# A causal triangle added by one product of 128 rows with the identity instead of two products of 64 rows

### What does this kernel compute?

```python
h = _layernorm(x, axis=-1) * (1 + ca) + sa
qkv = h @ w_qkv.T + b_qkv
q, k, v = jnp.split(qkv, 3, axis=2)           # then 16 heads of 8 columns each
att = jnp.einsum('bhqd,bhkd->bhqk', q, k) / np.sqrt(HD)
causal = jnp.tril(jnp.ones((s, s), dtype=bool))
att = jnp.where(causal[None, None], att, -jnp.inf)
att = jax.nn.softmax(att, axis=-1)
y = jnp.einsum('bhqk,bhkd->bhqd', att, v)
```

### What does the change do?

The triangle was added by two products per block and head, each with 64 rows (the head's own half of the partitions) and 64 key columns, from two constants, `mask_q` and `mask_k`. Now it is added by one product of 128 rows and 128 columns: the identity times `later_keys`, which holds -1e30 where the key comes after the query. The constants that are no longer needed are not built.

```diff
@@ -158,8 +158,7 @@
         bo_row = sb("bo_row", [P, D])
         identf = sb("identf", [P, P])
         identb = sb("identb", [P, P], BF16)
-        mask_q = sb("mask_q", [P, 2, 2, P], BF16)
-        mask_k = sb("mask_k", [P, 2, 2, 64], BF16)
+        later_keys = sb("later_keys", [P, P], BF16)
         before = sb("before", [P, P], BF16)
         onesb = sb("onesb", [P, P], BF16)
         stats = sb("stats", [P, BT, 6])
@@ -513,37 +512,20 @@
             nc.gpsimd.memset(mhalf[:], -0.5).then_inc(consts_ready, 1)
             for m in (identf, identb):
                 nc.gpsimd.memset(m[:], 0.0).then_inc(consts_ready, 1)
-            nc.gpsimd.memset(mask_q[:], 0.0).then_inc(consts_ready, 1)
-            nc.gpsimd.memset(mask_k[:], NEG).then_inc(consts_ready, 1)
+            nc.gpsimd.memset(later_keys[:], NEG).then_inc(consts_ready, 1)
             nc.gpsimd.memset(before[:], 1.0).then_inc(consts_ready, 1)
             nc.gpsimd.memset(onesb[:], 1.0).then_inc(consts_ready, 1)
-            pool.wait_ge(consts_ready, 7)
+            pool.wait_ge(consts_ready, 6)
             for m in (identf, identb):
                 nc.gpsimd.affine_select(out=m[:], in_=m[:], compare_op=ALU.not_equal, fill=1.0, base=0,
                                         pattern=[[-1, P]], channel_multiplier=1).then_inc(consts_ready, 1)
 
-            for e in range(2):
-
-
-                nc.gpsimd.affine_select(out=mask_q[:, e, 0, :], in_=mask_q[:, e, 0, :], compare_op=ALU.not_equal,
-                                        fill=1.0, base=-64 * e, pattern=[[-1, P]], channel_multiplier=1
-                                        ).then_inc(consts_ready, 1)
-                nc.gpsimd.affine_select(out=mask_q[:, e, 1, :], in_=mask_q[:, e, 1, :], compare_op=ALU.not_equal,
-                                        fill=1.0, base=63 - 64 * e, pattern=[[-1, P]], channel_multiplier=1
-                                        ).then_inc(consts_ready, 1)
-                nc.gpsimd.affine_select(out=mask_k[:, e, 0, :], in_=mask_k[:, e, 0, :], compare_op=ALU.is_gt,
-                                        fill=0.0, base=64 * e, pattern=[[1, 64]], channel_multiplier=-1
-                                        ).then_inc(consts_ready, 1)
-                nc.gpsimd.affine_select(out=mask_k[:, e, 1, :], in_=mask_k[:, e, 1, :], compare_op=ALU.is_ge,
-                                        fill=0.0, base=64 * e, pattern=[[1, 64]], channel_multiplier=-1
-                                        ).then_inc(consts_ready, 1)
+            nc.gpsimd.affine_select(out=later_keys[:], in_=later_keys[:], compare_op=ALU.is_gt, fill=0.0, base=0,
+                                    pattern=[[1, P]], channel_multiplier=-1).then_inc(consts_ready, 1)
 
             nc.gpsimd.affine_select(out=before[:], in_=before[:], compare_op=ALU.is_gt, fill=0.0, base=0,
                                     pattern=[[1, P]], channel_multiplier=-1).then_inc(consts_ready, 1)
-            for e in range(2):
-                pool.wait_ge(consts_ready, 18 + e)
-                nc.gpsimd.memset(mask_q[64 * e:64 * e + 1, e, 1, 0:64], 1.0).then_inc(consts_ready, 1)
-            pool.wait_ge(consts_ready, 20)
+            pool.wait_ge(consts_ready, 10)
 
             def deviation(b):
 
@@ -823,7 +805,7 @@
             for b in range(NB):
                 nc.tensor.matmul(psum[:, b, :], scb[:, b, :], wmod_s[:, 2 * D:6 * D],
                                  start=True, stop=True).then_inc(modrow_mm, 1)
-            pe.wait_ge(consts_ready, 20)
+            pe.wait_ge(consts_ready, 10)
             pe.wait_ge(w_in, 96)
             pe.wait_ge(modrow_copied, 2 * NB)
 
@@ -872,11 +854,8 @@
 
                 i, k0, w, col, _ = QUNITS[u % len(QUNITS)][j]
                 if k0 + w == (i + 1) * P:
-                    r = slice(64 * e, 64 * e + 64)
-                    for k in range(2):
-                        o = psum[:, QB[u % 2] + e, col + w - P + 64 * k:col + w - P + 64 * k + 64]
-                        mm = nc.tensor.matmul(o, mask_q[r, e, k, :], mask_k[r, e, k, :],
-                                              start=False, stop=k == 1, skip_group_check=True)
+                    o = psum[:, QB[u % 2] + e, col + w - P:col + w]
+                    mm = nc.tensor.matmul(o, identb[:], later_keys[:], start=False, stop=True, skip_group_check=True)
                 return mm
 
             def query_rest(buf, u, e, mm):
```

### Where does the old version spend its time?

How to read it: one execution, slowest core, us unless ns; L and a number is a source line. 1 busy time by engine, 2 the same in 40 slices (tenths; PEclk the granted TensorE clock), 3 DMA queues, 4 the chain that set the end, 5 groups by cost and what they waited for, 6 DMA issues and landing times.

```text
span 840.2 us, 15861 instructions
## 1 busy us (share of the span) xinstructions
PE 685.5 (82%) x5892; PEld 396.0 (47%) x5892; DVE 545.9 (65%) x1040; ACT 462.0 (55%) x935; POOL 396.0 (47%) x434
## 2 busy tenths in 40 slices
PE   5767999998998798898798998852069999999980
PEld 3433344333443333443333433232059998888870
DVE  6679999998987898987878886235033334343322
ACT  5930778777675477675567677620034444444420
POOL 6650322212461372452462453644705776786772
PEclk9976999999996699998699999955569999999995
DMA  5244255334110220220220000000143444553236
GB/s 138 76 146 155 79 102 103 74 66 71 39 40 3 70 76 11 78 77 3 77 70 9 2 3 27 32 20 25 51 121 68 66 80 96 97 100 39 26 32 212
DMA packets 61000, 55.86 MB, mean 66 GB/s; under 512 B 7040, under 2 KB 50560, under 8 KB 60928
## 3 DMA queue, kind: packets, MB, share of 16 engines
q1 hardware_dynamic: 47360, 45.40, 19.7%
q0 software_dynamic: 13568, 9.51, 8.3%
HBM read 29.19 MB, written 25.31 MB: 65 GB/s over the span
## 4 chain that ended last, share of the span: by engine, by line
PE 54%; DVE 17%; ACT 10%; issue 8%; POOL 5%; DMA 4%; SPq 1%; POOLq 0%; ACTq 0%; DVEq 0%
PE psum L922 14%; PE psum L1154 13%; DVE mx L1499 9%; PE psum L1178 9%; PE psum L908 7%; ACT prob_all L1316 6%; POOL slot_rows L677 3%; PE psum L868 3%; PE psum L939 2%; PE psum L878 1%; PE psum L1148 1%; PE psum L968 1%; DMA k_parts<-early 1%; ACT osb L1290 1%; ACT ys L1378 1%
## 5 line engine op out<-in xcount | busy, mean ns | idle before, releaser
L1316 ACT ACTIVATE prob_all<-psum 128x512 f32<-128x512 f32 x576 | 309.5, 602 | 146.5 <-PE psum L908 144.6
L1499 DVE TENSOR_REDUCE mx<-psum 128x2 f32<-128x1024 f32 (+3 forms) x384 | 345.6, 951 | 50.1 <-PE psum L878 32.4
L908 PE MATMUL psum<-stack 51*128 51x512 bf16 (+3 forms) x768 | 201.3, 343 | 23.9 <-ACT prob_all L1316 10.7
L692 POOL TENSOR_SCALAR_AFFINE_SELECT prob_all<-prob_all 128x512 f32<-128x512 f32 x128 | 79.3, 638 | 264.8 <-ACT prob_all L1316 264.7
L868 PE MATMUL psum<-stack 48*128 48x512 bf16 (+3 forms) x768 | 177.7, 355 | 24.1 <-DVE mx L1499 19.3
L922 PE MATMUL psum<-prob_all,vst 128*32 128x512 f32 (+3 forms) x1536 | 166.5, 532 | 2.6 <-POOL prob_all L692 1.9
L794 POOL DMA_INDIRECT sums<-ys,dest_of x80 | 124.7, 1558 | 78.5 <-ACT ys L1378 44.8
L908 PEld LDWEIGHTS psum<-stack 51*128 51x128 bf16 x768 | 56.0, 96 | 150.3 <-ACT prob_all L1316 67.5
L1872 DVE TENSOR_TENSOR hid<-psum,hT 128x512 f32<-128x512 f32 (+1 forms) x96 | 57.1, 602 | 99.9 <-ACT hT L1371 74.8
L878 PE MATMUL psum<-mask_k,mask_q 64*128 64x64 bf16 x1024 | 93.5, 199 | 0.0
L878 PEld LDWEIGHTS psum<-mask_k,mask_q 64*128 64x128 bf16 x1024 | 74.1, 102 | 16.4 <-issue 5.2
(11 more groups left out here) (179 smaller groups left out, 688.1 us busy)
## 6 DMA issues: line engine op xcount, KB each, us to landing
slot_rows<-fill SPq DMA_DIRECT2D x4, 1300.0 KB, 11.8
vals<-slot_rows SPq DMA_DIRECT2D x8, 650.0 KB, 6.2
stack<-q_parts SPq DMA_DIRECT2D x32, 96.0 KB
stack<-k_parts SPq DMA_DIRECT2D x32, 96.0 KB
xs<-x SPq DMA_DIRECT2D x4, 512.0 KB, 6.3
stack<-q_parts SPq DMA_DIRECT2D x32, 64.0 KB
stack<-k_parts SPq DMA_DIRECT2D x32, 64.0 KB
sums<-xs SPq DMA_DIRECT2D x4, 512.0 KB, 4.6
```

The source lines that it names most:

```text
L692: ins = nc.gpsimd.affine_select(out=v, in_=v, compare_op=ALU.is_ge, fill=0.0, base=0, pattern=[[0, GH], [1, P]], channel_multiplier=-1)
L908: return nc.tensor.matmul(psum[:, bank, col:col + w], kst[buf][r, hp, kb * P:kb * P + P], qst[buf][r, hp, qc * 512 + q0:qc * 512 + q0 + w] ...
L1316: nc.scalar.activation(probs[(m + kind) % NP][:, h, :], psum[:, bank_of(mix, m, s), :], ACT.Exp, scale=SCALE).then_inc(exped, 1)
L1499: ins = nc.vector.tensor_reduce(mx[:, part, :, hp, i], psum[:, QB[u % 2]:QB[u % 2] + 2, col:col + w], AX.X, ALU.max)
```

### How fast was the old version?

| | |
|---|---|
| median of 3 runs | 849.26 us (848.67 to 850.09) |
| profiled execution | 841.97 us, span 840.2 us |
| TensorE products busy | 685.5 us (82%), 5,892 instructions |
| TensorE weight loads busy | 396.0 us (47%), 5,892 instructions |
| VectorE busy | 545.9 us (65%), 1,040 instructions |
| ScalarE busy | 462.0 us (55%), 935 instructions |
| GpSimd busy | 396.0 us (47%), 434 instructions |
| query products, L868 | 177.7 us busy, 768, mean 355 ns; each one's weight load 96 ns |
| triangles, L878 | 93.5 us busy, 1,024, mean 199 ns; each one's weight load 102 ns |
| maxima, L1499 | 345.6 us busy, 384, mean 951 ns |
| chain that ended last | TensorE 54%, VectorE 17%, ScalarE 10%, issue 8% |

### What was expected?

The prediction took TensorE's order of work to set much of attention's pace, with no engine full. 160 masked units at 0.24 us add 38 us, about half hides, 18 us reach the end: 866 us, range 848 to 884.

### Faster or slower?

The kernel now needs 15.4% more time.

The changed kernel takes 978.85 us (median of 10 runs, 973.49 to 990.88) against 848.46 us for the kernel before, measured beside it: ratio 1.1541, 95% interval 1.1494 to 1.1588, slower by 15%. The profiled execution took 983.0 us, span 981.3 us, 141 us more than the span before.

What follows compares the result with a forecast made beforehand.

Steps and rivals of the forecast that it cites:

- Who sets the pace: In attention, about 57 to 513 us, no engine is full; TensorE's order of work sets much of the pace.
- That the two heads' streams overlap in the kernel before and a product of 128 rows ends that: In masked units, head streams on separate row halves overlap, 0.45 us; a 128 row product holds both halves, nearly single file.
- The price of a masked unit: In attention, 0.2 us more from nearly single file plus 0.05 us for a key product; 0.24 us in each of 160 units.
- The key product that could no longer start before the last triangle: In a masked unit, a key product now starting before the last triangle (309.66) can't any more: 0.05 us more.
- That half hides: Of 38 us added to TensorE's order, about half hides in waits for other engines; 18 us reach the end.
- The constants on GpSimd worth nothing: Constants GpSimd no longer builds save nothing, as it waits 4.20 us right after them for VectorE.
- The way to the other side: Triangles bound by loads and dispatch; 1,024 fewer TensorE instructions give back 0.03 us per triangle, half visible: 841 us; faster 0.12.

### Why was the prediction wrong?

The main cause of the 130 us (978.85 us instead of 848.46): a product of 128 rows among products of 64 rows leaves TensorE empty before it and behind it, about 0.11 us each way, and the changed kernel has 512 such products. Such a way to 128 rows and back is called a visit below. Behind 82 of the 512 stands another product that takes 128 rows in the kernel before too, so about one of the two steps is new there. With the same single product on 64 rows the kernel took 851.17 us instead of 978.85. With the 512 products kept at 128 rows but put side by side in 160 blocks it took 855.25 us. The Trainium skill, page TensorEngine Tiling (Array Packing), section Key Properties, states that changing the tiling mode, not just the tile, drains the TensorE. The timelines agree, with 0.22 us for a visit. They don't show whether the time goes into the draining or into the next weight load, which takes 0.10 us and starts only at the step.

- Who sets the pace: right. The prediction had TensorE's order as what VectorE and ScalarE wait for. In the changed kernel between 100 and 500 us VectorE waited 81.4 us for triangles, before 30.6, ScalarE 166.8 us for key products, before 120.1.
- That the two heads' streams overlap in the kernel before and a product of 128 rows ends that: right. In the kernel before a masked unit (the query scores of two heads, with triangles to be added) went by in 0.57 us with its two key products; in the changed kernel's order it would take 0.94 us even without the empty steps.
- The price of a masked unit, 0.24 us from its columns in single file: here the prediction failed. A unit with four triangles went from 0.57 to 1.82 us, 1.25 us more. About 0.88 us of it are four visits at 0.22 us. Only the other 0.37 us are single file, not far from the 0.25 us that the prediction had for it. It summed columns and left the change between 64 and 128 rows at nothing. Its sum has smaller flaws too. It took all 160 masked units to have four triangles, where 96 have four and 64 have two. And 0.2 and 0.05 us are 0.25, not 0.24: 40 us in 160 units, half of it 20, so about 869 us instead of 866. That doesn't bear on the outcome.
- The key product that could no longer start before the last triangle, 0.05 us: misread. In the program it stands ahead of that triangle anyway. It costs otherwise: it runs beside a 128 column piece, and the triangle has to wait for its 512 columns.
- That half hides: not borne out in the changed kernel. In a group at full clock TensorE's busy time grew from 25.84 to 32.72 us, 6.9 us, and the group became 5.1 us longer, so about a quarter hides. With 16 visits a group, where only one head's triangles took 128 rows, busy time grew by 3.2 us and the group by 1.9 us: four tenths hide.
- TensorE's clock: missing from the sum. It fell in attention from 0.91 to 0.83. By an estimate, 82 us of attention's 130 would be there at full clock (5.12 us in a group, 16 groups); the other 48 us of attention, and 11 us behind it, go with the lower clock. The split takes one group for all; another group at full clock gives 76 us instead of 82. The page TensorE: Matmul & The Clock Gate of the Trainium skill, section Part 1, says of the clock that "the default state is throttled, and activity releases the throttle." The run with each triangle issued twice fits that: more work in the array, and a clock of 0.861 instead of 0.831 in the profiled execution.
- The constants on GpSimd worth nothing: right. It now waits 6.59 us there for VectorE, where it waited 4.20 us.
- The way to the other side (the 1,024 TensorE instructions that are gone give time back): no sign of it. With one product of 64 rows per triangle, so 512 fewer products and loads, a group at full clock took 29.35 us against 29.37.

The empty time could have been read before the change, since the kernel before changes its row count here and there. In its timeline a product of 128 rows (L900) stands behind a 512 column product of 64 rows:

```profile
302.84 0.38 PE L908 MATMUL psum<-stack 51*128 51x512 bf16 x1
303.15 0.26 PE L900 MATMUL psum<-identb,mparts 128*96 128x128 bf16 x1
303.40 0.39 PE L908 MATMUL psum<-stack 51*128 51x512 bf16 x1
```

0.31 us from start to start, where 512 columns at 2.4 a nanosecond need 0.21: 0.10 us empty on the way there. On the way back 0.25 us pass for 128 columns that need 0.05; how much of that is the step and how much another wait can't be read off. With 0.10 us each way, 512 visits are 102 us of TensorE's order, before any of it hides, where the prediction had 38.

### What carries over to other kernels?

When small products share TensorE's array in row halves, keep everything that goes between them in the same row tiling, even at the price of more instructions; two products of 64 rows were far cheaper here than one of 128. Where a product must take all rows, put all of these side by side: 512 in 160 blocks cost 8 us, 512 scattered ones 130 us. Price a change of tiling by the start-to-start gap at one that is already in the trace, not by columns or by instructions.

### What did the runs show of the hardware that was not expected?

More work went with a higher clock: with every product of 128 rows issued twice the mean granted clock was 0.845 to 0.871 (4 executions) instead of 0.820 to 0.840 (12 executions). The 512 extra products cost 12 us at the medians, by the intervals between about -1 and 18 us, where at equal clock 1.68 us in each of 16 groups come to 27 us. And the loss does not grow evenly with the number of visits: 256 of them cost 35 us, at a mean clock of 0.877 to 0.901, about that of the kernel before; 512 cost 130 us, at 0.820 to 0.840. At full clock a group grew by 1.9 us with 16 of them and by 5.1 us with 32, as the waits that hide them are used up; the rest goes with the lower clock.
